# Cross-attention's row pass leads the column pass by 20 units instead of 26

## The chip, the cores and the metric

The kernel is one program on one core of a Trainium2 chip. The time is the device time of that core in microseconds (us); each number of the tables is one execution, or the median of three. A profile is one execution with the hardware profiler on, and its own time stands beside its span.

The engines are TensorE (PE; its weight loads are PEld), VectorE (DVE), ScalarE (ACT), GpSimd (POOL) and SyncE (SP), which here only issues DMAs. Each runs its own instructions in order and waits for the others on semaphores.

## What is computed

A pre-norm decoder layer on x of 8 batches, 256 tokens and width 128: causal self-attention with rotary positions, cross-attention to a context of 1601 positions, and a top-2-of-8 expert stage. The change touches only the cross-attention:

```python
Q = _split_heads(query @ wq + bq)          # 8 batches, 16 heads, 256 queries, 8 wide
K = _split_heads(key @ wk + bk)            # 1601 keys
V = _split_heads(value @ wv + bv)
scores = jnp.einsum('bhqd,bhkd->bhqk', Q, K) / np.sqrt(D_K)
log_w = jnp.log(weights + 1e-20)[:, None, None, :]
attn = jax.nn.softmax(scores + log_w, axis=-1)
out = jnp.einsum('bhqk,bhkd->bhqd', attn, V)
```

The softmax needs each query row's maximum over all 1601 keys before it can take an exponential.

## The kernel before

**Two passes.** The 16 heads are 4 groups (`G`) of 4 heads. A group's work on one batch is done twice. The *row pass* puts scores with queries on partitions into PSUM and VectorE takes their maxima. The *column pass* puts the scores again, keys on partitions, with the negated maxima as three more rows of the contraction; ScalarE takes the exponential of them, and TensorE multiplies with the values. The column pass goes in *units* of 128 keys, `KT` = 13 per group (the last of 65 keys), so 52 per batch and 416 in all.

**Row pass.** A group has `XA` = 26 ring jobs, each one matmul into one of three PSUM banks (`ring`), with one VectorE reduction of it into `x_pmax`: 24 jobs are 512 keys wide (line 1150, reduced at line 1311), and the last two cover the 65 keys left (four matmuls each, line 1156, reduced at line 1314). In this text the two are the *narrow* jobs and the others *wide* ones. A job may be written only when the job three places before it is drained (`wait_ge(drained, use - 2)`). After the 26th, and one more job, `group_max` (line 1321) makes `x_nmax`; four GpSimd operations split it into three bfloat16 parts (`x_mparts`).

**The maxima's way.** A later ring job, "maxima", is TensorE's transpose of `x_mparts` (line 1164). VectorE copies it to `x_mrows` (line 1327), SyncE issues two DMAs of it into rows of `x_q` (line 1114), and TensorE's first `S` matmul of the next group waits for them (`x_max_in`).

**Other ring jobs.** "sums" in unit 3 of each group (ScalarE's copy `x_u` of the finished group's `U`, made in unit 0, is transposed; VectorE takes a reciprocal and a product, lines 526 and 528), and in group 0 of each batch "turn" in unit 5 (VectorE copies `x_yT`, line 535) and "output" in unit 7 (VectorE adds to x, line 545). After group 1 of each batch VectorE computes `norm_stats` of the batch before (line 295, twice), and in the last batch also `norm_aggregate` (line 305, 14 times), both for the expert stage.

**What stands in a unit.** On TensorE, in order: the unit's four `S` matmuls (`scores_columns`, line 1201), its ring jobs of the row pass (`scores_rows`), the four `U` matmuls of the unit before (`values`, line 1177; the trace records each twice), then the maxima, sums, turn or output. `S` waits for the exponential of two units before. In the last batch's last two groups (`tail`) the `S` matmuls of the *next* unit are put ahead of the values. The function `cross_ring(g, kt, first, last)` says which ring jobs a unit has, and all engines read the same list.

**The lead.** Before, the row pass runs two whole groups ahead: unit kt of group g has two ring jobs of group g+2, so a group's jobs are exactly a group's units; narrow jobs fall in unit 12. The lead is built in the first batch: eight jobs before its first unit, three in each of its units 0 to 12, and about 2.1 in each of the other 39 (`first_scores`). In the last batch groups 2 and 3 have none, 26 units in all. The maxima job is in unit 9 (in the first batch in units 10, 8, 6 and 4; in group 2 of the last batch in unit 5).

**Code.** The first and the last batch are written out; the six between are one loop (`over_batches`).

Of the kernel before, what the change touches and what calls it, by code (L numbers as in the profile page):

```python
# [43 lines left out]
G = 4  # L44
GJ = 2 * G
KT = -(-S2 // P)
# [244 lines left out]
def norm_stats(dve, nm, x, b):  # L291

    for n in range(TT):
        t = slice(TT * b + n, TT * b + n + 1) if isinstance(b, int) else bass.ds(b * TT + n, 1)
        dve.bn_stats(nm.st[:, t, :].rearrange("p t s -> p (t s)"),
                     x[:, t, :].rearrange("p t d -> p (t d)")).then_inc(nm.counted, 1)
# [225 lines left out]
def vector_sums(dve, filled, normed, drained, use, group, g, bank, rec, y):  # L522

    sums = bank[:, 0:TT * P].rearrange("p (q h c) -> p q h c", q=TT, h=4)
    dve.wait_ge(filled, use + 1)
    dve.reciprocal(rec[:], sums[:, :, :, DK]).then_inc(normed, 1)
    dve.wait_ge(normed, group + 1)
    dve.tensor_tensor(y[:, :, 4 * DK * g:4 * DK * (g + 1)].rearrange("p q (h d) -> p q h d", h=4),
                      sums[:, :, :, 0:DK], rec[:].unsqueeze(3).broadcast_to([P, TT, 4, DK]),
                      ALU.mult).then_inc(drained, 1)  # L530


def vector_turn(dve, filled, drained, use, tiles, bank, yT):
    dve.wait_ge(filled, use + 1)
    dve.tensor_copy(yT[:, tiles[0]:tiles[-1] + 1, :],
                    bank[:, 0:len(tiles) * P].rearrange("p (t q) -> p t q", q=P)).then_inc(drained, 1)


def vector_output(dve, filled, drained, use, tiles, bank, x, b):

    n = len(tiles)
    part = x[:, TT * b + tiles[0]:TT * b + tiles[0] + n, :] if isinstance(b, int) else \
        x[:, bass.ds(b * TT + tiles[0], n), :]
    dve.wait_ge(filled, use + 1)
    dve.tensor_tensor(part, bank[:, 0:n * D].rearrange("p (t d) -> p t d", t=n), part, ALU.add)\
       .then_inc(drained, 1)
# [449 lines left out]
XA = 2 * 2 * TT * RC + 2  # L996
NG = B * G
EARLY = 8


def cross_banks():

    return [(j, qt, c, par) for j in range(2) for qt in range(TT) for c in range(RC) for par in range(2)] + \
           [(None, None, RC, par) for par in range(2)]


def first_scores(tile):


    one, total = EARLY + 3 * KT, (G + 1) * XA  # L1010
    return EARLY + 3 * tile if tile <= KT else one + (total - one) * (tile - KT) // ((G - 1) * KT)


def cross_ring(g, kt, first, last):

    jobs = []
    if first:
        jobs += [("scores", (n % XA, 1 + n // XA - g))
                 for n in range(first_scores(g * KT + kt), first_scores(g * KT + kt + 1))]
    elif not (last and g >= G - 2):  # L1020
        jobs += [("scores", (a, 2)) for a in range(XA * kt // KT, XA * (kt + 1) // KT)]
    busy = not (last and g >= G - 2)
    if kt == (10 - 2 * g if first else 9 if busy else 5) and not (last and g == G - 1):
        jobs.append(("maxima", 0))
    if kt == 3 and not (first and g == 0):
        jobs.append(("sums", 0))
    if kt in (5, 7) and g == 0 and not first:
        jobs.append((("turn", "output")[(kt - 5) // 2], range(TT)))
    return jobs


def cross_early():

    return range(EARLY)


def cross_uses(first, last):
    return sum(len(cross_ring(g, kt, first, last)) for g in range(G) for kt in range(KT))
# [10 lines left out]
def cross_attention_stage(nc, io, scr, ring, S4, U, x, stacks, operands, ident, identb, context, next_norm,  # L1049
                          experts):  # L1050
    with ExitStack() as ctx:
# [23 lines left out]

        PRO = XA + 1 + EARLY
        U0, UM, UL = cross_uses(True, False), cross_uses(False, False), cross_uses(False, True)
        assert UM % 3 == 0

        def base(b, first):  # L1080

            return PRO if first else (b - 1) * UM + PRO + U0

        def start_bank(first):
            return PRO if first else PRO + U0
# [3 lines left out]
        with nc.Block() as block:  # L1089
# [215 lines left out]
            @block.vector  # L1305
            def _(dve):
                def row_max(use, r, a, i):
                    j, qt, c, par = cross_banks()[a]
                    dve.wait_ge(filled, use + 1)
                    if c < RC:  # L1310
                        dve.tensor_reduce(pmax[i][:, par, TT * j + qt, c:c + 1], ring[r][:], AX.X,  # L1311
                                          ALU.max).then_inc(drained, 1)
                    else:
                        dve.tensor_reduce(pmax[i][:, par, :, c],
                                          ring[r][:, 0:2 * TT * RT].rearrange("p (n k) -> p n k", k=RT), AX.X,
                                          ALU.max).then_inc(drained, 1)

                def group_max(uses, i):

                    dve.wait_ge(drained, uses)  # L1320
                    dve.tensor_reduce(nmax[:], pmax[i][:], AX.X, ALU.max, negate=True).then_inc(maxed, 1)  # L1321

                def maxima_out(use, r, last_slot, loads):
                    dve.wait_ge(filled, use + 1)
                    if loads is not None:
                        dve.wait_ge(m_in[last_slot], loads * 32)
                    dve.tensor_copy(mrows[:], ring[r][:].bitcast(BF16)[0:2 * MC, 0:P])\
                       .then_inc(drained, 1)

                for a in range(XA):  # L1330
                    row_max(a, a % 3, a, 0)
                group_max(XA, 0)
                maxima_out(XA, XA % 3, 0, None)
                for a in cross_early():
                    row_max(XA + 1 + a, (XA + 1 + a) % 3, a, 1)

                def batch(b, first, last):
                    use, k = base(b, first), 0
                    whole = None if first else 1
                    for g in range(G):  # L1340
                        for kt in range(KT):
                            for kind, a in cross_ring(g, kt, first, last):
                                r = (start_bank(first) + k) % 3
                                if kind == "scores":
                                    row_max(use + k, r, a[0], (g + a[1]) % 2)
                                elif kind == "maxima":
                                    maxima_out(use + k, r, g, b + 1)
                                elif kind == "sums":
                                    pg = (g - 1) % G
                                    vector_sums(dve, filled, normed, drained, use + k, b * G + g - 1,  # L1350
                                                pg, ring[r], rec[pg % 2], y)
                                elif kind == "turn":
                                    vector_turn(dve, filled, drained, use + k, a, ring[r], yT)
                                else:
                                    vector_output(dve, filled, drained, use + k, a, ring[r], x, b - 1)
                                    done = use + k + 1
                                if whole is not None:
                                    group_max(use + k, whole)
                                    whole = None
                                if kind == "scores" and a[0] == XA - 1:  # L1360
                                    whole = (g + a[1]) % 2
                                k += 1
                        if g == 1 and not first:
                            dve.wait_ge(drained, done)
                            norm_stats(dve, next_norm, x, b - 1)
                            if last:
                                norm_aggregate(dve, next_norm, EARLY_TILES)

                over_batches(dve, batch)
                vector_sums(dve, filled, normed, drained, AFTER, NG - 1, G - 1, ring[AFTER % 3],  # L1370
                            rec[(G - 1) % 2], y)
                n = AFTER + 1
                vector_turn(dve, filled, drained, n, range(TT), ring[n % 3], yT)
                vector_output(dve, filled, drained, n + 1, range(TT), ring[(n + 1) % 3], x, B - 1)
                dve.wait_ge(drained, n + 2)
                norm_stats(dve, next_norm, x, B - 1)
# [384 lines left out]
```

## Time and profile before

| | us |
|---|---|
| median of 3 runs | 1007.37 (1005.86 to 1008.13) |
| the profiled execution | 1006.71 |
| its span, first to last instruction | 1004.9 |
| cross-attention, first to last exponential | 299.8 to 833.7 |
| VectorE busy / TensorE busy / ScalarE busy, share of the span | 80% / 91% / 59% |

The profile has a page (shares, 40 slices, the costliest groups of instructions), and the trace can be asked for the instructions in order of time. A row of such a timeline has the start, the duration, the engine, line, operation, what is written from what, the shapes, and how many instructions it merges; in brackets is the idle time just before it and who ended it. Durations overlap a little from one instruction to the next, so a cost is better taken from start to start.

### The profile page before, as it was taken

The numbers are of one execution on the slowest core, as the hardware profiler recorded it, in microseconds if no ns is written. First come the engines' busy times: TensorE is split into PE (matmuls) and PEld (weight loads), VectorE is DVE, ScalarE is ACT, GpSimd is POOL, SyncE is SP. The second block draws the span as 40 slices with busy tenths as digits, with TensorE's granted clock in tenths as the row PEclk, the third lists the DMA queues.
The fourth block names the chain that finished last, engine by engine and source line by source line (L and its number), as shares of the span: only waits on it lengthen the run. The fifth ranks groups of instructions, "written<-read, shape, count | busy, mean of one in ns | idle before, by whom it ended". The sixth has DMA issues, their size and how long they took to land. (4 is left out here: it accounts for less than half of the span.)

```text
span 1004.9 us, 25449 instructions
## 1 busy us (share of the span) xinstructions
PE 916.1 (91%) x8712; PEld 453.3 (45%) x8720; DVE 801.1 (80%) x1738; ACT 595.6 (59%) x697; POOL 160.6 (16%) x231
## 2 busy tenths in 40 slices
PE   1749999999389999999999999999999997999998
PEld 1425555555212333333333333333333325888887
DVE  7955777775589999999999999999999923755554
ACT  2414445445305777888878878788788795422221
POOL 8546223334100000000000000000000003200000
PEclk9978999999759999999999999999999996999999
DMA  5370777777752324242424232423232100000000
GB/s 164 125 204 24 244 240 250 239 247 231 198 175 99 78 42 81 42 81 40 79 40 79 43 76 44 75 45 74 46 73 59 23 2 2 1 11 1 10 10 11
DMA packets 55050, 90.68 MB, mean 90 GB/s; under 512 B 8289, under 2 KB 39265, under 8 KB 54617
## 3 DMA queue, kind: packets, MB, share of 16 engines
q1 hardware_dynamic: 55000, 90.04, 34.1%
q8 instruction: 30, 0.49, 0.2%
q14 instruction: 20, 0.16, 0.1%
HBM read 50.46 MB, written 37.98 MB: 88 GB/s over the span
## 5 line engine op out<-in xcount | busy, mean ns | idle before, releaser
L1274 ACT ACTIVATE x_probs<-S 128x1024 f32<-128x1024 f32 (+1 forms) x416 | 424.0, 1026 | 132.2 <-PE S L1201 120.5
L1311 DVE TENSOR_REDUCE x_pmax<-ring 128x1 f32<-128x512 f32 x768 | 476.1, 680 | 21.4 <-PE ring L1150 20.9
L1177 PE MATMUL U<-x_probs,x_v 128*9 128x256 f32 (+1 forms) x3328 | 258.4, 382 | 2.0 <-ACT x_u L1265 0.4
L1150 PE MATMUL ring<-x_k,x_q 51*128 51x512 bf16 x768 | 205.2, 394 | 19.7 <-DMA x_v<-scr_v 10.8
L1201 PE MATMUL S<-x_q,x_k 54*128 54x256 bf16 (+1 forms) x1664 | 164.9, 276 | 0.6 <-ACT x_probs L1274 0.4
L1201 PEld LDWEIGHTS S<-x_q,x_k 54*128 54x128 bf16 (+1 forms) x1664 | 48.9, 96 | 161.3 <-issue 117.8
L1150 PEld LDWEIGHTS ring<-x_k,x_q 51*128 51x128 bf16 x768 | 64.2, 94 | 88.2 <-DVE x_pmax L1311 54.9
L796 ACT ACTIVATE s_probs<-S 128x1024 f32<-128x1024 f32 x64 | 51.6, 811 | 80.2 <-PE S L736 79.0
L1533 ACT ACTIVATE e_silu<-S 128x512 f32<-128x512 f32 x64 | 38.3, 598 | 100.7 <-PE S L1468 100.7
L1177 PEld LDWEIGHTS U<-x_probs,x_v 128*9 128x9 f32 (+1 forms) x3328 | 49.9, 88 | 100.9 <-issue 72.6
L1288 POOL TENSOR_TENSOR x_mparts<-x_nmax,x_zero 128x8 bf16<-128x8 f32 x32 | 6.4, 201 | 510.5 <-DVE x_nmax L1321 510.5
L854 DVE TENSOR_REDUCE s_nmax<-ring 128x2 f32<-128x512 f32 (+1 forms) x96 | 59.7, 682 | 15.4 <-PE ring L686 11.5
L1581 DVE TENSOR_TENSOR e_hid<-S,e_silu 128x512 f32<-128x512 f32 x64 | 44.0, 691 | 25.5 <-PE S L1468 22.1
L1490 PEld LDWEIGHTS ring<-e_wd,e_hid 128*128 128x128 f32 x512 | 61.9, 191 | 2.4
L1490 PE MATMUL ring<-e_wd,e_hid 128*128 128x128 f32 x512 | 62.1, 275 | 0.0
L1468 PE MATMUL S<-e_x_part,e_wg_part 128*128 (+1 forms) x192 | 58.1, 411 | 1.2 <-DVE e_hid L1581 1.2
L1627 DVE SCALAR_TENSOR_TENSOR e_res<-ring,e_r_cw,e_res 128x128 f32 (+1 forms) x112 | 31.5, 344 | 31.9 <-PE ring L1490 31.9
L1468 PE MATMUL S<-e_x_part,e_wu_part 128*128 (+1 forms) x192 | 54.6, 393 | 0.0
L1468 PEld LDWEIGHTS S<-e_x_part,e_wu_part 128*128 128x128 f32 x192 | 36.5, 190 | 8.0
L186 POOL TENSOR_TENSOR c_rest<-c_keys,c_k 128x1601 f32<-128x1601 f32 x8 | 25.8, 3225 | 88.0 <-ACT c_k L176 88.0
L164 DVE TENSOR_TENSOR c_v<-ring,c_bv 128x128 f32<-128x128 f32 (+1 forms) x128 | 25.0, 256 | 17.5 <-PE ring L146 17.4
L1468 PEld LDWEIGHTS S<-e_x_part,e_wg_part 128*128 128x128 f32 x192 | 34.5, 193 | 7.2 <-DVE e_hid L1581 1.9
(175 smaller groups left out, 930.1 us busy)
## 6 DMA issues: line engine op xcount, KB each, us to landing
scr_ks<-c_k SPq DMA_DIRECT2D x48, 400.2 KB, 6.5
x_k<-scr_ks SPq DMA_DIRECT2D x64, 300.2 KB
scr_v<-c_v SPq DMA_DIRECT2D x8, 936.0 KB, 7.9
x_v<-scr_v SPq DMA_DIRECT2D x32, 234.0 KB
c_ctx<-in_ctxT SPq DMA_DIRECT2D x8, 800.5 KB, 7.0
e_wd<-scr_ks_self SPq DMA_DIRECT2D x8, 384.0 KB, 4.2
x_q<-scr_qs SPq DMA_DIRECT2D x64, 48.0 KB
scr_qs_self<-x_k SPq DMA_DIRECT2D x10, 256.0 KB, 3.7
```

The costliest lines, as they stand in the source:

```text
L796: act.activation(probs[:, u % 4, :, 0:w], S[:, u % 2, :, 0:w], ACT.Exp)\
L854: dve.tensor_reduce(out, ring[r][:].rearrange("p (n k) -> p n k", n=cnt), AX.X, ALU.max, negate=True).then_inc(drained, 1)
L1150: pe.matmul(ring[r][:], qb[g][rows, j, qt * P:(qt + 1) * P], kb[g][rows, j, RW * c:RW * (c + 1)], start=True, stop=True)\
L1177: mm = pe.matmul(U[32 * t:32 * t + VW, 0:T], vv[g][0:m, kt, t, :], probs[0:m, (g * KT + kt) % 4, par, j * T:(j + 1) * T], start=(kt == 0), ...
L1201: mm = pe.matmul(S[0:m, u % 2, par, j * T:(j + 1) * T], kb[g][rows, j, kt * P:kt * P + m], qb[g][rows, j, :], start=True, stop=True)
L1274: act.activation(probs[0:m, u % 4, :, :], S[0:m, u % 2, :, :], ACT.Exp)\
L1311: dve.tensor_reduce(pmax[i][:, par, TT * j + qt, c:c + 1], ring[r][:], AX.X, ALU.max).then_inc(drained, 1)
L1468: mm = pe.matmul(out, stationary(i), moving(j), start=(n == 0), stop=(n == len(PAIRS) - 1))
L1490: mm = pe.matmul(yb[e % 2][:, t * D:(t + 1) * D], hid[(FT * e + f) % 4][:, t * P:(t + 1) * P], wd[:, e, f, :], start=(f == 0), stop=(f == ...
L1533: act.activation(act_out[k % 2][:], gate[k % 2], ACT.Silu).then_inc(silued, 1)
L1581: dve.tensor_tensor(hid[k % 4][:], upb[k % 2], act_out[k % 2][:], ALU.mult)\
L1627: dve.scalar_tensor_tensor(out=res[:, one, :].rearrange("p t d -> p (t d)"), in0=yb[e % 2][:, t * D:(t + 1) * D], scalar=r["cw"][:, one, e ...
```

## The change

The lead becomes 20 units (`LAG` = 6, `PER` = 2 jobs in a unit). Units 0 to 5 of group g have the last 12 jobs of group g+1, and units 6 to 12 the first 14 of group g+2. The narrow jobs fall in unit 5 instead of 12, and `group_max` in unit 6 instead of unit 0 of the next group (in group 0, where "turn" follows the narrow jobs as the next ring job, right behind that). In the first batch the 39 units behind the first 13 have 71 ring jobs of the row pass instead of 83: seven of them have one instead of two, and none has three, where five had before. In the last batch units 0 to 5 of group 2 have the 12 jobs. The maxima job is in units 10, 9, 8 and 9 in the first batch, and in unit 9 everywhere else, the last batch's group 2 too. The total of jobs is the same.

```diff
 EARLY = 8
+LAG = 6
+PER = XA // KT
...
-    one, total = EARLY + 3 * KT, (G + 1) * XA
+    one, total = EARLY + 3 * KT, G * XA + PER * (KT - LAG)
...
-    elif not (last and g >= G - 2):
-        jobs += [("scores", (a, 2)) for a in range(XA * kt // KT, XA * (kt + 1) // KT)]
-    busy = not (last and g >= G - 2)
-    if kt == (10 - 2 * g if first else 9 if busy else 5) and not (last and g == G - 1):
+    elif kt < LAG and not (last and g == G - 1):
+        jobs += [("scores", (PER * (KT - LAG + kt) + i, 1)) for i in range(PER)]
+    elif kt >= LAG and not (last and g >= G - 2):
+        jobs += [("scores", (PER * (kt - LAG) + i, 2)) for i in range(PER)]
+    if kt == ((10, 9, 8, 9)[g] if first else 9) and not (last and g == G - 1):
...
-                    whole = None if first else 1
+                    whole = None
...
-                                    group_max(use + k, whole)
+                                    group_max(*whole)
                                     whole = None
                                 if kind == "scores" and a[0] == XA - 1:
-                                    whole = (g + a[1]) % 2
+                                    whole, unit = (use + k + 1, (g + a[1]) % 2), kt
                                 k += 1
+                            if whole is not None and kt != unit:
+                                group_max(*whole)
+                                whole = None
```

What moves is seen best in the instructions in a row. Line numbers behind the change are three higher.

VectorE in the last batch, from the middle of group 1 to the middle of group 2, before:

```order
L1311 TENSOR_REDUCE x_pmax<-ring 128x1 x12
L1327 COPY x_mrows<-ring 24x128
L1311 TENSOR_REDUCE x_pmax<-ring 128x1 x4
L1314 TENSOR_REDUCE x_pmax<-ring 128x4 x2
L295 BN_STATS e_n_stats<-x 128x6 x2
L302 MEMSET e_n_eps 128x1
L305 BN_AGGR e_n_meanvar<-e_n_stats 128x2 x14
L526 RECIPROCAL x_rec<-ring 128x8
L528 TENSOR_TENSOR x_y<-ring,x_rec 128x2x32
```

Here no reduction is left behind the statistics.

The same place with the change:

```order
L1330 COPY x_mrows<-ring 24x128
L1314 TENSOR_REDUCE x_pmax<-ring 128x1 x6
L295 BN_STATS e_n_stats<-x 128x6 x2
L302 MEMSET e_n_eps 128x1
L305 BN_AGGR e_n_meanvar<-e_n_stats 128x2 x14
L1314 TENSOR_REDUCE x_pmax<-ring 128x1 x8
L526 RECIPROCAL x_rec<-ring 128x8
L528 TENSOR_TENSOR x_y<-ring,x_rec 128x2x32
```

The statistics and the 14 aggregates stood behind the last reduction of all; now the 12 reductions of group 2's units 0 to 5 stand behind them (ten are seen, two at line 1317 follow).

TensorE in the last batch's group 2, from the maxima job (line 1164) in unit 5 on, before; the `S` matmul that waits for `x_max_in3` comes 25 rows behind the maxima job:

```order
L1164 MATMUL ring<-identb,x_mparts 24x128 [waits x_ring_drained,x_msplit]
L1201 MATMUL S<-x_q,x_k 128x256 [waits x_exped]
L1201 MATMUL S<-x_q,x_k 128x256 x3
L1177 MATMUL U<-x_probs,x_v 9x256 [waits x_exped]
L1177 MATMUL U<-x_probs,x_v 9x256 x3
L1201 MATMUL S<-x_q,x_k 128x256 [waits x_exped]
L1201 MATMUL S<-x_q,x_k 128x256 x3
L1177 MATMUL U<-x_probs,x_v 9x256 [waits x_exped]
L1177 MATMUL U<-x_probs,x_v 9x256 x3
```

Behind it come `S` and `U` of unit after unit, none of which waits for its result.

The same job on TensorE with the change, in unit 9:

```order
L1167 MATMUL ring<-identb,x_mparts 24x128 [waits x_ring_drained,x_msplit]
L1204 MATMUL S<-x_q,x_k 128x256 [waits x_exped]
L1204 MATMUL S<-x_q,x_k 128x256 x3
L1180 MATMUL U<-x_probs,x_v 9x256 [waits x_exped]
L1180 MATMUL U<-x_probs,x_v 9x256 x3
L1204 MATMUL S<-x_q,x_k 65x256 [waits x_exped]
L1204 MATMUL S<-x_q,x_k 65x256 x3
L1180 MATMUL U<-x_probs,x_v 9x256 [waits x_exped]
L1180 MATMUL U<-x_probs,x_v 9x256 x3
L1204 MATMUL S<-x_q,x_k 128x256 [waits x_exped,x_max_in3]
L1204 MATMUL S<-x_q,x_k 128x256 x3
```

From the maxima job to the `S` matmuls that wait for its DMAs there are now two units.

VectorE in group 0 of a batch (the last; in the loop it is the same), before:

```order
L1311 TENSOR_REDUCE x_pmax<-ring 128x1 x4
L535 COPY x_yT<-ring 128x256
L1311 TENSOR_REDUCE x_pmax<-ring 128x1 x4
L545 TENSOR_TENSOR x<-ring,x 128x256
```

Wide reductions stand on both sides of the copy.

The same place on VectorE with the change:

```order
L1314 TENSOR_REDUCE x_pmax<-ring 128x1 x2
L1317 TENSOR_REDUCE x_pmax<-ring 128x4 x2
L535 COPY x_yT<-ring 128x256
L1324 TENSOR_REDUCE x_nmax<-x_pmax 128x8
L1314 TENSOR_REDUCE x_pmax<-ring 128x1 x4
L545 TENSOR_TENSOR x<-ring,x 128x256
```

The `x_yT` copy now comes right behind the two narrow reductions (line 1317), and `x_nmax` behind it.

VectorE in group 2 of the first batch, from the maxima job of group 1 on, before:

```order
L1327 COPY x_mrows<-ring 24x128
L1311 TENSOR_REDUCE x_pmax<-ring 128x1 x10
L1314 TENSOR_REDUCE x_pmax<-ring 128x4 x2
L1311 TENSOR_REDUCE x_pmax<-ring 128x1
L1321 TENSOR_REDUCE x_nmax<-x_pmax 128x8
L1311 TENSOR_REDUCE x_pmax<-ring 128x1 x4
L526 RECIPROCAL x_rec<-ring 128x8
L528 TENSOR_TENSOR x_y<-ring,x_rec 128x2x32
L1311 TENSOR_REDUCE x_pmax<-ring 128x1 x6
```

The two narrow reductions (line 1314) stand together, five jobs ahead of the sums.

The same place on VectorE with the change:

```order
L1330 COPY x_mrows<-ring 24x128
L1314 TENSOR_REDUCE x_pmax<-ring 128x1 x11
L1317 TENSOR_REDUCE x_pmax<-ring 128x4
L526 RECIPROCAL x_rec<-ring 128x8
L528 TENSOR_TENSOR x_y<-ring,x_rec 128x2x32
L1317 TENSOR_REDUCE x_pmax<-ring 128x4
L1314 TENSOR_REDUCE x_pmax<-ring 128x1
L1324 TENSOR_REDUCE x_nmax<-x_pmax 128x8
L1314 TENSOR_REDUCE x_pmax<-ring 128x1 x8
L1330 COPY x_mrows<-ring 24x128
```

The narrow reductions stood together, and are now on both sides of the sums.

## Rows read from the trace of the kernel before

**Rows 1.** The page: busy us, share of the span, instructions.

```profile
PE 916.1 (91%) x8712; PEld 453.3 (45%) x8720; DVE 801.1 (80%) x1738; ACT 595.6 (59%) x697; POOL 160.6 (16%) x231
```

**Rows 2.** Busy time in stretches: first batch's groups 1-3, a middle batch, last group 2.

```profile
core 0: us, PE busy (x) PEld busy (x) DVE busy (x) ACT busy (x) POOL busy (x), PEclk, DMA share, GB/s
324.46:376.27 51.81, 50.19 (x586) 17.85 (x584) 50.35 (x96) 40.44 (x42) 2.42 (x12) 1.00 0.31 59
509.18:575.64 66.46, 65.46 (x772) 23.40 (x770) 64.60 (x124) 53.92 (x57) 3.24 (x16) 1.00 0.31 60
808.64:821.05 12.41, 11.97 (x159) 3.39 (x159) 2.17 (x21) 12.35 (x15) 0.81 (x4) 1.00 0.01 2
```

**Rows 3.** Timeline of ScalarE, steady batch: the copies that mark each group.

```profile
527.37 0.37 ACT L1265 COPY x_u<-U 128x256 f32<-128x256 f32 x1
543.72 0.37 ACT L1265 COPY x_u<-U 128x256 f32<-128x256 f32 x1
```

**Rows 4.** Timeline of VectorE, a group of the steady batch, with its idle times.

```profile
560.13 4.26 DVE L1311 TENSOR_REDUCE x_pmax<-ring 128x1 f32<-128x512 f32 x7
564.31 0.19 DVE L526 RECIPROCAL x_rec<-ring 128x8 f32<-128x8 f32 x1
...
564.68 7.35 DVE L1311 TENSOR_REDUCE x_pmax<-ring 128x1 f32<-128x512 f32 x12
...
573.60 1.29 DVE L1311 TENSOR_REDUCE x_pmax<-ring 128x1 f32<-128x512 f32 x2 [0.25 <-PE ring L1150]
...
575.77 0.69 DVE L1311 TENSOR_REDUCE x_pmax<-ring 128x1 f32<-128x512 f32 x1 [0.21 <-PE ring L1150]
```

**Rows 5.** Timeline of TensorE in the steady batch: S matmuls of units in a row.

```profile
532.55 0.39 PE L1201 MATMUL S<-x_q,x_k 54*128 54x256 bf16 x4
...
533.64 0.39 PE L1201 MATMUL S<-x_q,x_k 54*128 54x256 bf16 x4
...
536.01 0.39 PE L1201 MATMUL S<-x_q,x_k 54*128 54x256 bf16 x4
...
536.44 1.02 ACT L1274 ACTIVATE x_probs<-S 128x1024 f32<-128x1024 f32 x1 [0.17 <-PE S L1201]
```

**Rows 6.** Timeline of VectorE at the end of group 1, with the statistics.

```profile
542.04 0.75 DVE L1314 TENSOR_REDUCE x_pmax<-ring 128x4 f32<-128x260 f32 x2
542.71 0.47 DVE L295 BATCH_NORM_STATS2 e_n_stats<-x  x2
543.10 0.67 DVE L1311 TENSOR_REDUCE x_pmax<-ring 128x1 f32<-128x512 f32 x1
```

**Rows 7.** Timeline of TensorE and VectorE at the turn, group 0 of a batch.

```profile
582.75 0.44 PE L509 MATMUL ring<-ident,x_y 128*128 128x128 f32 x2
583.11 0.12 PEld L1201 LDWEIGHTS S<-x_q,x_k 54*128 54x128 bf16 x4 [0.17 <-ACT x_probs L1274]
...
583.51 0.41 DVE L535 COPY x_yT<-ring 128x256 f32<-128x256 f32 x1
```

**Rows 8.** Timeline of the last batch: group 1's end, maxima DMAs, aggregates.

```profile
805.26 1.44 SPq L1114 DMA_DIRECT2D x_q<-x_mrows  x2
...
808.20 0.12 PEld L1201 LDWEIGHTS S<-x_q,x_k 54*128 54x128 bf16 x4 [0.43 <-DMA x_q<-x_mrows]
...
808.55 0.47 DVE L295 BATCH_NORM_STATS2 e_n_stats<-x 128x6 f32<-128x128 f32 x2
...
809.06 1.04 DVE L305 BATCH_NORM_AGGREGATE e_n_meanvar<-e_n_stats 128x2 f32<-128x6 f32 x14
```

**Rows 9.** Timeline of the last batch's group 2, around the maxima job.

```profile
815.01 0.23 PE L1164 MATMUL ring<-identb,x_mparts 128*24 128x128 bf16 x1
...
815.27 0.21 DVE L1327 COPY x_mrows<-ring 24x128 bf16<-24x128 bf16 x1 [1.44 <-PE ring L1164]
...
816.91 0.39 PE L1201 MATMUL S<-x_q,x_k 54*128 54x256 bf16 x4
```

**Rows 10.** DMA issues: KB each, median us to landing.

```profile
c_wk<-in_xwk SPq DMA_DIRECT2D x1, 64.0 KB, 1.9
```

## The prediction

> **What bounds the kernel now.** I read the page first: TensorE 91% busy, VectorE 80% [rows 1]. The stretches say more [rows 2]: a middle batch of 66.46 us has VectorE busy for 64.60 and ScalarE for 53.92, the first batch's groups 1 to 3 look alike, and in group 2 of the last batch, which has no row pass, VectorE works 2.17 us of 12.41 and ScalarE 12.35. So VectorE paces while there are ring jobs, and ScalarE afterwards. A group takes 16.35 us with the row pass [rows 3] (13 units, 1.26 each) and 12.41 without (0.95 each). The change trades one for the other: 12 jobs leave a stretch that VectorE paces and enter one where it is idle. Their price in the first place is VectorE's, in the second only what a unit grows by.
>
> In order of time VectorE shows its price [rows 4]: a wide reduction every (564.31 - 560.13) / 7 = 0.597 us, the sums 0.37 (564.31 to 564.68), and it idles twice in a group, for 0.25 behind the maxima job and 0.21 behind the narrow pair. TensorE needs 1.09 us for a unit of two ring jobs when nothing holds it, from one S to that of the next unit (532.55 to 533.64) [rows 5], against VectorE's 1.19. So TensorE gains 0.1 a unit until the three banks are full. VectorE then has its next job only about 0.2 us early. The narrow pair shows this reserve too: VectorE is done in 0.67 (542.04 to 542.71) [rows 6], 0.5 sooner than a wide pair, and idles for 0.21.
>
> **First batch: 5.4 us less.** Group 0 is unchanged. Groups 1 to 3 take 51.81 us with 83 jobs [rows 2]. Three steady groups and five more jobs would be 3 x 16.35 + 5 x 0.597 = 52.0, which agrees. With the change it is three steady groups less seven jobs. A unit with one job saves VectorE 0.60. TensorE, though, needs near 1.0 for it: less than the 1.09 of a pair, more than the 0.9 or so in which ScalarE takes its exponential. I take 1.0, which leaves VectorE idle for 1.0 - 0.6 less the reserve of 0.2. Saved per such unit: 0.6 - 0.2 = 0.4. Also the narrow jobs of one group now stand on both sides of the sums, the first of them alone in its unit: I add 0.2. So 3 x 16.35 - 7 x 0.4 + 0.2 = 46.45, and 51.81 - 46.45 = 5.4. The ends: 0.6 saved per unit (7.0 less) and 0.1, if TensorE paces at 1.09 (3.5 less).
>
> **Middle batches: 2.1 us more.** Three things move, none in number. (a) The two statistics behind group 1. Before, they stand right behind the narrow pair, where VectorE would idle: from the pair to the next wide reduction it is 1.06 with them [rows 6], and about 0.96 without (0.67, the idle 0.21 [rows 4] and the overlap of two rows), so they cost 0.1. With the change they stand among wide jobs, where VectorE has no idle time near: 0.39 (542.71 to 543.10). That is +0.3 a batch. (b) In group 0 the turn meets the narrow pair in unit 5. TensorE spends 0.36 on it (582.75 to 583.11), VectorE 0.41 at most [rows 7]; the two grow alike, so the idle time behind the pair stays, with little reserve left for the output job two units on: +0.05. (c) The narrow pair's idle 0.21 moves from unit 0 to unit 6 in each group, at the same size, since the banks are full in both places; x_nmax goes with it, at the same price. Together 0.35 x 6 = 2.1. The ends: 0, if these fall into idle time after all, and 0.36 for TensorE's turn on top in all of them, (0.35 + 0.36) x 6 = 4.3. The wait for the maxima at a group's start doesn't grow, as unit 12 is now a wide one.
>
> The key and value loads get six more units before they are read. No wait on them shows behind the start of the stage, so I take nothing for it.
>
> **Last batch: 3.6 us more.** Group 2 gets six units with ring jobs, and the statistics with the 14 aggregates now stand ahead of them. From the first exponential E of group 2: VectorE reaches its first job of unit 0 at E + 0.3 (the lag of the steady batch: 564.68 [rows 4] less two periods of 16.35 is 531.98, and eight reductions on, 536.76, is unit 8's first, 0.3 behind its exponential at 536.44 [rows 5]), but for the statistics and aggregates, 808.55 to 809.06 + 1.04, 1.5 us [rows 8]. TensorE may write the twelfth job only when the ninth is drained, so 9 x 0.597 + 0.37 = 5.7 later. Then the narrow job's matmuls, about 0.2, and S and the exponential's start behind it, 0.43 as in 536.01 to 536.44 [rows 5]: unit 6's exponential starts at E + 8.2. Before, six units take 6 x 0.955 = 5.7, and a little more for the copy x_u in unit 0, say 5.8. That is +2.4. If nothing of the aggregates shows it is 0.9; without TensorE's earliness at the end, 3.3.
>
> Then the maxima job, in unit 9 for 5. Its result is wanted by the third S behind it. Before, that S comes 1.90 behind the transpose (815.01 to 816.91), and the copy ends 0.47 behind it (815.27 + 0.21) [rows 9]. The two DMAs are issued in 1.44, so the second starts 0.72 behind the first [rows 8]; the smallest landing that the trace gives is 1.9 from its issue [rows 10]. Sum: 0.47 + 0.03 + 0.72 + 1.9 = 3.1. TensorE waits for 1.2, and the exponentials with it, as ScalarE paces here and has two S buffers only. The ends: 0, if it lands with the end of the issues (0.47 + 0.03 + 1.44 = 1.94), and 1.5, if only at 808.20, where the row names it (2.94 behind 805.26, so 3.44). Before, seven units lie between, which hides all of it. Last batch: 2.4 + 1.2 = 3.6.
>
> **The sum.** -5.4 + 2.1 + 3.6 = +0.3 us. The profiled execution took 1006.71, 0.66 below the median of 1007.37; I add the difference to the median: 1007.7.
>
> [...] The stretches have TensorE at 65.46 of 66.46 us, more than VectorE [rows 2]. [...]
>
> **Rivals.** (1) *What moves falls into idle time.* VectorE idles 0.46 in a group; if the statistics, aggregates and turn are absorbed, by TensorE's being late anyway, the middle costs 0 and the last batch 0.9 + 1.2 = 2.1: -5.4 + 2.1 = -3.3, so 1004.1. For it: they were nearly free before. Against it: only because they stood at an idle place. (2) *TensorE becomes the bound in group 0 (the slower side).* There the narrow pair, turn and output are close, 0.36 of turn in a unit where VectorE has less than TensorE. If that shows in full, the middle is 4.3 and the last batch's group 0 adds 0.4: 1007.7 + 2.2 + 0.4 = 1010.3. It decides from the point where VectorE's idle time in units 5 to 8 of group 0 is over 0.3 more than before. Against it: VectorE's copy grows by as much. (3) *TensorE paces the first batch.* At 0.1 per unit for 0.4 the gain is 3.5 less the 0.2 or so, and the sum +2.3: 1009.7. (4) *The change doesn't move the end*, because ring jobs fill the tail differently; that is my forecast's own neighbourhood and has no time of its own.
>
> **How the numbers follow.** My forecast, 1007.7 with about 2 us to each side for its terms' small errors: 0.5. Rival 1, and what lies between it and the forecast on the fast side: 0.27. Rivals 2 and 3 and mixes of them: 0.23. A measurement of this kernel can tell about 0.2%, 2.0 us, from no change, so faster means below 1005.4 and slower above 1009.4. The range that leaves out 2 in 10 is 1003.6 to 1010.6. Chances: faster 0.27, same 0.50, slower 0.23.
>
> **What would show it.** The first batch: groups 1 to 3 take 46.4 us for 51.81. A middle batch: 66.8 for 66.46, the statistics with no idle time ahead or behind, and the idle 0.2 behind the narrow pair in unit 6. The last batch: group 2 at 12.4 + 3.6 = 16.0 us, with a wait of TensorE for the maxima's DMA of 1.2 at its end. The prediction is wrong if the single-job units take 1.2, if the middle batches keep 66.5 or less, or if the S of group 3 doesn't wait.

## The result, and the profile after

| | before | changed | changed, shifted 36 |
|---|---|---|---|
| median, us | 1007.75 | 1042.32 | 1008.8 |
| all runs, us | 1005.86 to 1009.82 | 1040.20 to 1043.59 | 1006.6 to 1012.49 |
| ratio to before (95%) | | 1.034 (1.0314 to 1.0367) | 1.0021 (1.0006 to 1.0036) |
| span of the profiled execution | 1004.9 | 1040.8 | 1007.1 |

The third column's ratio is against the kernel before on the same chip, where that one's median was 1006.43.

The change made the kernel 3.4% slower, 35 us. I had forecast 1007.7, no difference. The third column is the first experiment, and anticipates the answer: nearly all of the loss is where the loop's code lies in TensorE's program, and has nothing to do with ring jobs, maxima or leads.

The page of the changed kernel has VectorE busy for the same time as before (801.1 us before [rows 1]) in a longer span, and its slices lose one in three or four, where before it was 9 throughout. TensorE's granted clock dips in the same slices or the next. Below it is the queue by which instructions are loaded, which has 75 packets; before it has 30.

```profile
PE 930.9 (89%) x8720; PEld 451.6 (43%) x8720; DVE 804.1 (77%) x1738; ACT 597.6 (57%) x697; POOL 160.5 (15%) x231
...
DVE  7955777666689999979799799799799963655554
...
PEclk9969999998659999989989899899899997899999
...
q8 instruction: 75, 1.23, 0.5%
```

The same row of the page before:

```profile
q8 instruction: 30, 0.49, 0.2%
```

The stretches of the changed kernel (columns as in [rows 2]) are a middle batch, the inside of it, the end of the loop's turn, and the start of the next:

```profile
444.67:517.50 72.83, 68.22 (x772) 23.52 (x770) 64.71 (x124) 54.20 (x57) 3.24 (x16) 0.95 0.28 57
456.00:513.00 57.00, 56.04 (x658) 20.00 (x654) 54.83 (x106) 46.04 (x49) 2.97 (x15) 1.00 0.27 54
513.20:516.76 3.56, 0.59 (x9) 0.09 (x8) 1.39 (x3) 0.82 (x1) 0.00 (x0) 0.85 0.02 5
516.76:526.00 9.24, 8.85 (x62) 2.31 (x64) 5.34 (x9) 4.47 (x5) 0.00 (x0) 0.50 0.59 110
```

A batch takes 72.83 us for 66.46, but inside it the clock is full and VectorE is busy for 54.83 of 57.00, as before. The loss is at the seam. There TensorE does not start a matmul for about 3 us (2.98 in the timeline below), and in the 9.24 us behind it its granted clock is 0.50, half of the full one. The timeline shows who waits for whom at the seam, where the loop branches back to its first instruction:

```profile
513.17 0.62 PE L1180 MATMUL U<-x_probs,x_v 128*9 128x256 f32 x8
516.76 0.14 PEld L1204 LDWEIGHTS S<-x_q,x_k 54*128 54x128 bf16 x4 [3.47 <-issue]
516.77 0.61 PE L1204 MATMUL S<-x_q,x_k 54*128 54x256 bf16 x4 [2.98 <-issue]
...
517.50 1.02 ACT L1277 ACTIVATE x_probs<-S 128x1024 f32<-128x1024 f32 x1 [3.48 <-PE S L1204]
...
517.84 1.29 DVE L1314 TENSOR_REDUCE x_pmax<-ring 128x1 f32<-128x512 f32 x2 [3.25 <-PE ring L1153]
...
519.48 0.40 PE L1204 MATMUL S<-x_q,x_k 54*128 54x256 bf16 x2 [0.38 <-issue]
...
521.21 0.61 PE L1204 MATMUL S<-x_q,x_k 54*128 54x256 bf16 x4
...
523.15 0.61 PE L1204 MATMUL S<-x_q,x_k 54*128 54x256 bf16 x4
```

The same place in the kernel before, where TensorE does not wait:

```profile
508.12 0.62 PE L1177 MATMUL U<-x_probs,x_v 128*9 128x256 f32 x8
...
508.67 0.39 PE L1201 MATMUL S<-x_q,x_k 54*128 54x256 bf16 x4
```

In the changed kernel ScalarE and VectorE wait for TensorE, and TensorE for "issue", which is nothing that the semaphores tell. A packet of the instruction queue starts inside this wait, at 514.2 us, and between 437 and 778 us the kernel before has none. So I took it that TensorE had no instruction to run, and the experiments test that. Behind it a unit takes 1.94 us (521.21 to 523.15) for 1.19, at a clock of 0.50, and TensorE paces instead of VectorE. The copies that mark the groups measure the price. Changed kernel:

```profile
498.74 0.37 ACT L1268 COPY x_u<-U 128x256 f32<-128x256 f32 x1
518.92 0.37 ACT L1268 COPY x_u<-U 128x256 f32<-128x256 f32 x1 [0.41 <-PE U L1180]
538.96 0.37 ACT L1268 COPY x_u<-U 128x256 f32<-128x256 f32 x1
```

Changed kernel, shifted by 36 instructions:

```profile
539.73 0.37 ACT L1270 COPY x_u<-U 128x256 f32<-128x256 f32 x1
556.55 0.37 ACT L1270 COPY x_u<-U 128x256 f32<-128x256 f32 x1
572.97 0.37 ACT L1270 COPY x_u<-U 128x256 f32<-128x256 f32 x1
590.11 0.37 ACT L1270 COPY x_u<-U 128x256 f32<-128x256 f32 x1
```

The group that crosses the seam takes 20.18 for 16.42 us, and the next one 20.04 for 17.14: 3.8 + 2.9 = 6.7 us per seam. The loop has six turns and so five seams: 33 us, and the medians differ by 1042.3 - 1008.8 = 33.5 (by the two ratios, 3.2% of 1007 = 32).

### The profile page after: what moved, and what is told of

It is laid out like the page before. It is cut to its first block and busy times, and to the rows that moved or that the text cites. A ratio compares the mean times of both kernels' runs of the same rounds, so it can differ in the third digit from the quotient of the medians.

```text
span 1040.8 us, 25451 instructions
## 1 busy us (share of the span) xinstructions
PE 930.9 (89%) x8720; PEld 451.6 (43%) x8720; DVE 804.1 (77%) x1738; ACT 597.6 (57%) x697; POOL 160.5 (15%) x231
## 3 DMA queue, kind: packets, MB, share of 16 engines
q8 instruction: 75, 1.23, 0.5%
## 5 line engine op out<-in xcount | busy, mean ns | idle before, releaser
L1180 PE MATMUL U<-x_probs,x_v 128*9 128x256 f32 (+1 forms) x3328 | 266.9, 394 | 0.8 <-ACT x_u L1268 0.4
L1153 PE MATMUL ring<-x_k,x_q 51*128 51x512 bf16 x768 | 212.1, 408 | 21.0 <-DMA x_v<-scr_v 11.1
L1204 PE MATMUL S<-x_q,x_k 54*128 54x256 bf16 (+1 forms) x1664 | 171.3, 282 | 20.5 <-issue 19.2
```

The costliest lines, as they stand in the source:

```text
L1153: pe.matmul(ring[r][:], qb[g][rows, j, qt * P:(qt + 1) * P], kb[g][rows, j, RW * c:RW * (c + 1)], start=True, stop=True)\
L1180: mm = pe.matmul(U[32 * t:32 * t + VW, 0:T], vv[g][0:m, kt, t, :], probs[0:m, (g * KT + kt) % 4, par, j * T:(j + 1) * T], start=(kt == 0), ...
L1204: mm = pe.matmul(S[0:m, u % 2, par, j * T:(j + 1) * T], kb[g][rows, j, kt * P:kt * P + m], qb[g][rows, j, :], start=True, stop=True)
```

## The experiments

**The place of the loop (theory A) or its jobs at the seam (theory B).** The first batch's code comes ahead of the loop. The change takes 12 ring jobs out of it, and with them 36 of TensorE's instructions (counted in the built programs; a ring job is a weight load and a matmul, a narrow one four of each), so the loop starts 36 instructions earlier. The shift puts them back as instructions that wait for a semaphore long reached, where TensorE waits for loads anyway:

```diff
+                for _ in range(2 * 36):
+                    pe.wait_ge(set_up, 1)
                 pe.wait_ge(load_in[0], 16 * NL)
                 for a in range(XA):
```

Two such waits make one instruction: with 256 waits the trace has 128 more of TensorE's records.

> The changed kernel with 36 more instructions on TensorE (two waits each, on a semaphore that is long reached) ahead of the cross-attention stage, where TensorE waits for loads anyway. They put the loop over the middle batches back to the very place in TensorE's program where it stood before the change, since the change took 36 instructions out ahead of it. Theory A (the place of the loop's code): the stall of about 3.4 us at each of the five back edges and the half clock behind it go, the instruction queue has about 30 packets as before and not 75, and a middle batch takes 66.4 to 66.9 us for 73; the time is then near the first prediction, 1004 to 1009 us. Theory B (the jobs that straddle the back edge make TensorE wait there): nothing changes, 1041 to 1044 us.

1008.8 us, ratio 1.0021 (1.0006 to 1.0036), 30 packets in the instruction queue; a middle batch has 66.7 us and the full clock:

```profile
505.33:572.05 66.72, 65.75 (x772) 23.46 (x770) 64.34 (x125) 53.95 (x57) 3.21 (x16) 1.00 0.31 60
```

The same on the kernel before, with 128 for 36:

> The kernel before the change, with 128 such instructions ahead of the cross-attention stage; its ring jobs and its lead are untouched. Theory A: its loop now also stands badly, so about 3.4 us of stall at five back edges and the slow clock behind them, 1035 to 1045 us with about 75 packets in the instruction queue. Theory B: 1007 to 1009 us, with about 30.

1041.7 us, ratio 1.035 (1.0327 to 1.0373), 75 packets, and the same seam in a kernel whose ring jobs are untouched:

```profile
524.27 0.14 PEld L1203 LDWEIGHTS S<-x_q,x_k 54*128 54x128 bf16 x4 [3.90 <-issue]
524.27 0.61 PE L1203 MATMUL S<-x_q,x_k 54*128 54x256 bf16 x4 [3.41 <-issue]
```

The first repairs the changed kernel, the second breaks the old one. Theory B is out.

**The size of a piece.** With 256:

> The kernel before the change, with 256 such instructions. Theory A, if code comes in pieces of 16 KB as the packets' size says (256 instructions of 64 bytes): the loop stands at the same place within a piece as before, so 1007 to 1010 us. If mere distance counted, as slow as with 128 or slower. Theory B: 1007 to 1010 us too.

1027.9 us, ratio 1.0209 (1.0187 to 1.0232), so the total missed what I expected. The loop, though, is what theory A says: 31 packets, and each middle batch 66.4 to 66.5 us from the first exponential to the next batch's. What I had not priced are the 256 instructions themselves. The stage's first exponential comes at 319.9 us for 299.8, as late as its first ring job, here with the kernel before's above it:

```profile
277.55 1.03 PE L1150 MATMUL ring<-x_k,x_q 51*128 51x512 bf16 x3 [10.83 <-DMA x_v<-scr_v]
297.60 1.01 PE L1150 MATMUL ring<-x_k,x_q 51*128 51x512 bf16 x3 [32.27 <-issue]
```

The 256 instructions run from 269.5 to 297.5 us, 0.11 us each, and the first 70 or so fit beside TensorE's wait for loads. So a loop 256 instructions further on ran as at its old place, and one 128 on (above) did not: it is not distance that counts. Nor is it the delay that stalls the loop: 256 instructions delay the stage by 20 us and its loop runs well, 76 (below) delay it by 0.2 us and its loop stalls.

**The width of the good window.** Two runs that go together, and a third, 76:

> The kernel before with 48 more instructions on TensorE ahead of the stage. [...] If the cause were anything else than the place, both would be like their unshifted kernel.

> The changed kernel with 18 more instructions, so its loop stands 18 ahead of the place that was good before. [...] A middle batch of 66.7 us if good, 73 if bad.

> The kernel before with 76 more instructions ahead of the stage. [...]

| kernel | the loop's place, from before's | a middle batch | packets | time, us |
|---|---|---|---|---|
| changed; the same 36 behind the loop | -36 | 70 to 74 | 75 | 1042.3; 1045.4 |
| changed, shifted 18 | -18 | 70 to 75 | 75 | 1046.5 |
| before; changed, shifted 36 | 0 | 66.5; 66.7 | 30 | 1007.8; 1008.8 |
| before, shifted 48 | +48 | 66.5 | 30 | 1009.2 |
| before, shifted 76 | +76 | 72 to 74 | 75 | 1043.7 |
| before, shifted 128 | +128 | 70 to 72 | 75 | 1041.7 |
| before, shifted 256 | +256 | 66.5 | 31 | 1027.9 |

(The batches are those of the loop but its last, which ends at no seam, from first exponential to first exponential.) For the first two I had thought either state possible, for 76 a bad place and 1036 to 1045 us. The first two came out like their unshifted kernels, so they alone don't show the place as the cause; 76 does: a middle batch of the kernel before takes 72 to 74 us there for 66.5. The good places begin between -18 and 0 and end between +48 and +76, so the window is 48 to 94 wide.

An estimate from counts agrees. TensorE has 1722 records between two back edges: 770 matmuls, 770 weight loads, and 182 that set registers, wait or branch. Records count as instructions here, also the two of each `U` matmul: in the first batch's straight code, between 305 and 436 us of the kernel before, the instruction queue's packets come 12 times behind the first for 3076 of them, 256 each. A packet has 16.4 KB (1.23 MB in 75), 64 bytes for each. If code comes in such pieces, a body of 1722 touches seven of them at 7 x 256 - 1722 = 70 places in every 256, and eight at the others. The three runs of this step, and the next, are single ones, against a single run of before at 1007.2 or 1007.7; differences of 35 us need no more.

**A control.** The same 36 instructions, behind the last batch:

> The changed kernel with the same 36 instructions behind the last batch instead of ahead of the stage: as many instructions, but the loop stays where it was. Theory A: no help, 1042 to 1048 us, 75 packets. If the instructions helped in another way (the program's length, what follows), near 1009.

1045.4 us. So it is not the number of instructions that matters, but how many stand ahead of the loop.

**The terms of my sum, at the good place.** Both edits here are on the shifted kernel.

```diff
-    if kt == ((10, 9, 8, 9)[g] if first else 9) and not (last and g == G - 1):
+    if kt == ((10, 9, 8, 9)[g] if first else 7 if last and g == G - 2 else 9) and not (last and g == G - 1):
```

> The changed kernel at the good place, with only the last batch's maxima job of group 2 moved from unit 9 to unit 7. My term: TensorE's wait at the end of that group, 1.0 to 1.2 us, goes, and group 2 gets shorter by it, 16.9 to 15.9 us. If the maxima's DMAs weren't its cause, nothing moves. A wait of at most 0.3 us for the GpSimd split may come in unit 7.

The last batch's group 2 goes from 16.93 to 15.86 us, and of that 0.97 in its last unit (1.87 to 0.90 between two exponentials). The wait that goes is seen in the shifted kernel, with its cause:

```profile
819.10 0.22 PE L1167 MATMUL ring<-identb,x_mparts 128*24 128x128 bf16 x1
...
819.63 1.44 SPq L1117 DMA_DIRECT2D x_q<-x_mrows  x2
...
822.15 0.39 PE L1206 MATMUL S<-x_q,x_k 54*128 54x256 bf16 x4 [1.07 <-DMA x_q<-x_mrows]
```

The single time, 1009.67 us, does not show it; the start varies by more (the stage's first exponential comes at 301.3 us here, at 298.6 in the shifted kernel).

```diff
-                        if g == 1 and not first:
-                            dve.wait_ge(drained, done)
-                            norm_stats(dve, next_norm, x, b - 1)
-                            if last:
-                                norm_aggregate(dve, next_norm, EARLY_TILES)
+                            if g == 2 and kt == 5 and not first:
+                                dve.wait_ge(drained, done)
+                                norm_stats(dve, next_norm, x, b - 1)
+                        if g == 2 and last:
+                            norm_aggregate(dve, next_norm, EARLY_TILES)
```

> The changed kernel at the good place, with only the statistics moved behind unit 5 of group 2 and the aggregates behind group 2. My terms: a middle batch's third group goes from 16.77 to about 16.4 us, since the statistics fill VectorE's idle time behind the narrow jobs, and the last batch's group 2 loses about 1.5 us of aggregates, and 0.9 more if the half clock that is seen there for 3.4 us comes from TensorE's wait behind them: 16.9 to 14.3 to 15.4.

1003.6 us, in a single run. The third group of a middle batch goes from 16.77 to 16.38 us, 0.39 each time, and the last batch's group 2 from 16.93 to 14.26. The shifted kernel shows why the first is 0.39 and not nothing: the statistics stand among wide reductions, with no idle time ahead or behind.

```profile
536.76 2.48 DVE L1316 TENSOR_REDUCE x_pmax<-ring 128x1 f32<-128x512 f32 x4 [0.25 <-PE ring L1153]
539.16 0.48 DVE L295 BATCH_NORM_STATS2 e_n_stats<-x  x2
539.56 4.85 DVE L1316 TENSOR_REDUCE x_pmax<-ring 128x1 f32<-128x512 f32 x8
```

And the second is 2.7, the top of what I expected, for the reason below: while VectorE aggregates, TensorE waits 1.16 us for a bank, and from 808.7 us on its granted clock is 0.50 for 3.4 us. With the aggregates moved that wait is gone, and the clock is 1.00 over the whole group.

```profile
806.52 1.04 DVE L305 BATCH_NORM_AGGREGATE e_n_meanvar<-e_n_stats 128x2 f32<-128x6 f32 x14
...
808.18 0.39 PE L1153 MATMUL ring<-x_k,x_q 51*128 51x512 bf16 x1 [1.16 <-DVE x_pmax L1316]
...
808.72 1.04 PE L1180 MATMUL U<-x_probs,x_v 128*9 128x256 f32 x8
```

**Both, against the kernel before.**

> The changed kernel with the 36 instructions, and two steps moved to idle places: in the last batch the maxima job of group 2 in unit 7 for 9, and in every batch the statistics behind unit 5 of group 2 (behind the narrow jobs) for the end of group 1, the 14 aggregates of the last batch behind group 2. By my prediction's terms these give back 1.2 us, 0.2 to 0.3 in each of seven batches and 1.2 to 1.5 us: 3.5 to 4.5 us below the kernel with the 36 instructions alone, and below the kernel before if that one is near 1007. If the terms were wrong, no more than 1 us.

1002.82 us, ratio 0.9964 (0.995 to 0.9978), so 0.4% less than the kernel before, and 6.0 us below the shifted kernel. I had expected 3.5 to 4.5. A middle batch takes 66.33 us, which gives 2.3 in six, and the last batch's group 2 13.32 for 16.93. The latter, 3.6, is more than the 2.4 to 2.7 of my terms for it, as the half clock goes too (1.00 over the group).

```profile
502.47:568.80 66.33, 65.48 (x772) 23.48 (x770) 64.30 (x125) 53.94 (x56) 3.21 (x16) 1.00 0.31 60
```

## Why the prediction was wrong

**The step that failed is one that wasn't in the sum.** I wrote of the middle batches: "Three things move, none in number." What stands inside the loop I compared step by step; that the loop itself had moved, since the code ahead of it got shorter, I did not ask. The row of 30 packets of instructions was on the page before, and none of them lies between 436 and 779 us, the loop's later turns. So the loop's later five turns ran from code that the first had loaded, and there was something to lose. None of my rivals had it, and my slow end, 1010.6, was 32 us too low.

The runs put this in its place: where the loop's code lies. At the good places tried, 0, +48 and +256, no packet of instructions comes in the loop's later five turns, and TensorE branched back five times with no wait. At the places tried to either side (-36, -18, +76, +128) 45 more packets come in five turns, nine in each, and TensorE waits 2.9 to 3.5 us behind the branch back, and 4.6 to 4.9 with a shift of 76. In each of these waits a packet starts 0.3 to 1.0 us behind its beginning; with the shift of 76 there are two. That the good places are those where the body touches seven pieces of 256 instructions and not eight is my estimate: its 70 places lie in the window of 48 to 94. Why seven pieces would stay loaded and eight not was not shown; no run here changed the body's length.

**The sum itself, read at the good place** (shifted kernel, profiled execution):

| term | forecast | measured |
|---|---|---|
| first batch, groups 1 to 3 | 46.4 for 51.81: -5.4 | 47.55: -4.3 |
| a middle batch | 66.8 for 66.46: +0.35 | 66.71: +0.25 |
| statistics in a middle batch | +0.3 over before, 0.39 in all | 0.39 in all |
| last batch, group 2 | 16.0 for 12.41: +3.6 | 16.93: +4.5 |
| of it the wait for the maxima | 1.2 | 1.0 |
| the sum | +0.3 | rows above: +1.7; ratio 1.0021: +2.1 (0.6 to 3.6) |

- *First batch.* The direction was right, the size 1.1 us too hopeful. A unit with one ring job does get shorter, by more than rival 3 allowed and less than my 0.4: (3 x 16.35 - 47.55) / 7 = 0.21 each, with the split narrow pair in it. From one exponential to the next such units took 1.09 to 1.22 us (1.36 with the sums), not 1.0, so TensorE had no reserve of 0.2 to spare. (My ends for this term, 7.0 and 3.5, leave out the 0.2 for the split pair that the sum has.)
- *Middle batches.* Within 0.1 us. Statistics in the open cost their whole 0.39. That the turn and the narrow pair go together cost nothing: group 0 takes 17.10 for 17.27. Rival 2 was wrong in mechanism, and so was rival 1: the turn was absorbed, but neither the statistics nor the aggregates were.
- *Last batch.* The wait for the maxima was forecast at 1.2 and is 1.0 to 1.1 (I took 1.9 us for the smallest landing of a DMA, and the trace of before has one of 1.8, which gives 1.1). The 0.9 too little is the clock, which costs 1.25 (16.93 - 15.68) and is offset by 0.3 that I had too much: I counted the aggregates as 1.5 us of VectorE and nothing more. In the unshifted changed kernel the clock happened to stay at 1.00 there and the group took 15.68, near my 16.0; in three others with the same last batch or the maxima moved it was 0.50 for 3.4 us behind the same wait of 1.16, and the group took 16.93, 16.82 and 15.86.

So with the loop's code where it was before, the forecast of no change would have stood, a little to the slow side, and in part by luck: the first and the last batch came out 1.1 and 0.9 us too slow, the middle batches together 0.6 too fast.

**TensorE's busy share.** In the first batch's groups 1 to 3 TensorE is busy for 50.19 of 51.81 us [rows 2], and yet units with one job did get shorter, by 0.21 us each, if by half of what I took. So that share did not say how much they could shrink.

## What to carry to other kernels

Ask of every edit ahead of a large hardware loop where the loop's code ends up (here TensorE's, of 1722 records): compare the instruction queue's packets between the two versions, here 30 and 75, and look for a wait for "issue" behind a branch, with nothing that releases it. Here 36 instructions dropped before the loop cost 3.4%, and putting them back took it to 0.2%. A comparison of two versions is one of schedules only if both stand well; shift both before judging either. And ask of small fixed work whether its engine idles where it stands: moving two statistics by six units gave 0.39 us a turn.

## What I had not expected of the hardware

- A loop whose body has 1722 TensorE instructions ran with no wait at its back edge at three starting places (0, +48, +256), and stalled TensorE for 2.9 to 4.9 us there at four others (-36, -18, +76, +128).
- The stall cost about as much again behind it (6.7 us a seam in the changed kernel, 3.0 of it the wait). From within TensorE's wait of 2.9 to 4.9 us, or from its end, its granted clock was 0.50 for 6.8 to 10.2 us, in which a unit of the changed kernel took 1.94 us for 1.19. A wait of 1.16 us in the last batch was followed by 3.4 us at 0.50 in three runs, and by none in two others.
- An instruction that only holds two satisfied waits took TensorE 0.11 us (256 of them in 28.0 us).
